# Layer 2's edge products in float32r parts, the parts made by ACT and DVE, and the x rows of the destinations no longer copied: a graph network kernel

## The chip, the cores and the metric

One core of a Trainium2 chip. The metric is the time of one execution on the device in microseconds; the median of three runs of the kernel before is 3638.66 us (3636.65 to 3649.99). The engines are named as in the profile: PE (matrix products; PEld is its weight load), DVE (elementwise, scans, statistics), ACT (activations and copies), POOL (issues the indirect DMAs) and SP (issues the plain DMAs).

## The reference, cut to what matters

100,000 nodes of 128 channels, 25,000 edges sorted by destination.

```python
h = maximum(_layernorm(x), 0)
xn = _bn(h, g0, be0)
h = _bn(relu(_gcn_conv(xn, src, dst, edge_weight, W1, b1)), g1, be1)        # 128 -> 256
h = _bn(relu(agg(h) @ Wrel2 + brel2 + h @ Wroot2), g2, be2)                  # 256 -> 256
h = _bn(relu(agg(h) @ Wrel3 + brel3 + h @ Wroot3), g3, be3)                  # 256 -> 128
out = x + h
# agg(h) = segment_sum(edge_weight[:, None] * h[src], dst); _bn: mean and variance over all nodes
```

## The kernel before, in words

Everything is float32. Five phases run one after another with a barrier between them: norm (layer norm, first moments), l1, l2, l3 (one layer each), out (last batch norm, turn to rows, add x). In each phase a **dense stream** takes all nodes in 98 tiles of 1024 and an **edge stream** takes the edges in 49 chunks of 512. The dense stream computes every node as if it had no incoming edge. For the nodes that do have one, the edge stream computes the true value, and in the out phase those rows are written over the dense rows by indirect DMAs from POOL.

`pipeline` writes out the order of the work on each engine. The phase is cut into turns, four to a round. In a turn each engine goes once through the streams in the order in which `side_by_side` got them. A stage with lag L works in turn T on unit T - L of its stream. The dense stream has a unit in each turn, the edge stream in every second turn, so one **period** is two turns: two tiles and one chunk. Each engine executes its instructions strictly in that order and stops at a semaphore that isn't there yet.

In l2 the order of the streams is `[splitting, edge_layer, dense]`.

- **Splitting** (L1039 to L1057, DVE alone, lag `late` = 8 tiles). A dense tile in float32 is cut into a float32r **top** (L1053, a cast) and a **rest** (L1055, the tile minus the top), four halves of 128x512 each, into buffers for two tiles. It waits for the products of the tile two before, because those read the same buffer.
- **Dense** (L997 to L1036). PE makes four outputs of 128x512 for a tile; each is a sum of six float32r products: top weights with top, top weights with rest, rest weights with top, for two blocks of channels (L1011). Two PSUM banks take turns, so PE starts output u only when ACT has read output u - 2 with its Relu (L1023). DVE then takes the statistics (L1034). Lag 9.
- **Edges** (`edge_layer`, L1063 on). Their stages have lags in chunks: turning the gathered rows 1, source products 2, messages and scan 3, `rel` (the aggregated sums times Wrel2, L1219) 4, `dst` (the destination's own values times Wroot2, L1240, added into the same bank) 5. `rel` and `dst` are four float32 products each. In a turn PE goes through table(0), dst, table(1), turn, source, rel of its chunks and then the dense products of its tile. None of these stages needs a result that another engine makes in the same turn for the same chunk ahead of it, except the second half of table, which uses ACT's copy of the first.

Also in l2, POOL gathers 512 rows of x per chunk (L1175), SP stores them in `x_dst`, and in out SP loads them again for the add (L1562). In l2 and l3 the dense stream starts eight turns after the edge stream.

The lines of the order that the prediction follows, on PE in `dst` and in the split (before):

```python
terms = [(wfold[n][:, k, mc], hd_in[:, j, k, :]) for k in range(kb)]   # dst, float32
...
i2, j2 = before(i, j, 2, NS)
wait_use(dve, mm[j2], i2, per)          # parts: all four outputs of tile t-2
...
splitting, dense = dense_layer(ph, 2, 2, 2, h1, h2, ps)
side_by_side(ph, DI, [splitting, edge_layer(ph, 2, ps, ES), dense], ...)
```

Of the kernel before, what the change touches and what calls it, by code (L numbers as in the profile page):

```python
# [31 lines left out]
P = 128  # L32
# [73 lines left out]
def pipeline(eng, rounds, streams, total=None):  # L106
# [7 lines left out]
    most = max(slots for slots, _ in streams)  # L114
    extra = max(-(-lag // slots) for slots, stages in streams for lag, _ in stages)

    def round_(i):
        for turn in range(most):
            for slots, stages in streams:
# [8 lines left out]
    peeled = min(extra + 1, rounds)  # L128
# [14 lines left out]
def side_by_side(ph, rounds, works, total=None, last={}):  # L143
# [4 lines left out]
    def run(eng, name):  # L148
        parts = [w[name](eng) for w in works if name in w]
        if parts:  # L150
            pipeline(eng, rounds, [(slots, stages) for slots, stages, _ in parts], total)
            for _, _, end in parts:
                if end:
                    end()
# [29 lines left out]
def build(nc, x, src, dst, ew, prm, out):  # L184
# [29 lines left out]
    x_dst = dram("x_dst", (EC, P, EG, C))  # L214
# [18 lines left out]
    with keep:  # L233
# [5 lines left out]
        zero_row = sb("zero_row", [P, 2 * TC])  # L239
# [4 lines left out]
        wparts = [sb(f"wroot2_{n}", [C, 2, H1], FR) for n in ("top", "rest")]  # L244
        bias = [None] + [sb(f"bias{n}", [C, k]) for n, k in ((1, 2), (2, 2), (3, 1))]
# [12 lines left out]
        ones = sb("ones", [P, 128])  # L258
# [3 lines left out]
        moments = sb("moments0", [C, TC])  # L262
# [6 lines left out]
        wroot[2], wfold[1] = front_sb("wroot2", [C, 2, H1]), front_sb("w1_fold", [C, 1, H1])  # L269
        mval = front_sb("map_values", [P, ET, 2])  # L270
# [5 lines left out]
                    for key, n in (("map", 1), ("rows", ES), ("x", ES), ("out", 1))}  # L276
# [4 lines left out]
        with Phase(nc, "setup") as ph:  # L281
# [16 lines left out]
            above, count = ph.sb("above", [1, EI, DI - 1]), ph.sb("rounds", [1, 5, EI])  # L298
            pst, pst2, pst3, pst4 = ph.pb("ps", 1), ph.pb("ps2", 1), ph.pb("ps3", 1), ph.pb("ps4", 5)
# [64 lines left out]
            def _(pool):  # L364
# [9 lines left out]
                pool.iota(pos_t[:, :], pattern=[[P, ET]], base=0, channel_multiplier=1).then_inc(cst, 1)  # L374
# [101 lines left out]
        def norm_rows(ph, stored):  # L476
# [7 lines left out]
            sm, df, q, ve, nm, rs, nb = (ph.sb(f"ln_{n}", [P, LS, G]) for n in ("sum", "dif", "q", "ve", "nmean", "rstd", "nbias"))  # L484
            ps = ph.pb("ln_ps", 1)
# [18 lines left out]
            def vector(dve):  # L504
# [13 lines left out]
                def pair_steps(a):  # L518
# [3 lines left out]
                    part = slice(a, a + 2)  # L522
                    bits = lambda t: t[:, part, :].bitcast(I32)
                    v, y, t = ve[:, part, :], rs[:, part, :], df[:, part, :]
                    todo = [
                        lambda: [dve.tensor_tensor(sm[:, part, :], bs[:, part, :, 1], bs[:, part, :, 4], ALU.add),
                                 dve.tensor_tensor(df[:, part, :], bs[:, part, :, 1], bs[:, part, :, 4], ALU.subtract),
                                 dve.tensor_tensor(q[:, part, :], bs[:, part, :, 2], bs[:, part, :, 5], ALU.add)],
                        lambda: [dve.tensor_scalar(nm[:, part, :], sm[:, part, :], -0.5, None, ALU.mult),
                                 dve.tensor_scalar(q[:, part, :], q[:, part, :], 1.0 / C, EPS, ALU.mult, ALU.add),  # L530
                                 dve.scalar_tensor_tensor(df[:, part, :], df[:, part, :], 0.25, df[:, part, :], ALU.mult, ALU.mult)],
# [1085 lines left out]
```

## Time and profile before

| what | value |
|---|---|
| median of three runs | 3638.66 us |
| the profiled execution | 3627.83 us, its span 3626.0 us |
| PE busy | 3006.6 us (83%) |
| DVE, ACT, POOL busy | 2409.7, 1847.7, 1390.9 us |
| DMA | 1193.40 MB, mean 329 GB/s |

The busy shares are averages over five phases with different limits, so they are to be read phase by phase. A PE busy for 100% of a stretch has no gap in it. A float32 product of 128x512 stands in the trace as two records. The float32r product stands as one; its recorded duration overlaps that of the next, so the distance between starts is what it takes.

### The profile page before, as it was taken

Reading aid. Unit: us, or ns where it says so; the run is one execution under the profiler, and the core shown is the slowest. Engines: PE = TensorE matmul, PEld = TensorE weight load, DVE = VectorE, ACT = ScalarE, POOL = GpSimd, SP = SyncE. Lnnn points to the kernel's source line nnn. Section 1 sums busy time; section 2 is a strip of 40 time slices with the busy share of each in tenths; the row PEclk is TensorE's granted clock in tenths of the full one; section 3 lists DMA queues with packets and bytes.
Section 4 is the critical chain, followed back from the end, with each engine's and each line's share of the span. In section 5 each row is a group of like instructions: output and inputs, shape, how many; then the busy total and the mean of one; then the engine's idle time right before and its main releaser. Section 6 shows DMA issues by size and latency. Waiting matters only on the chain. (4 is left out here: it accounts for less than half of the span.)

```text
span 3626.0 us, 49573 instructions
## 1 busy us (share of the span) xinstructions
PE 3006.6 (83%) x11465; PEld 1795.8 (50%) x11465; DVE 2409.7 (66%) x5287; ACT 1847.7 (51%) x3090; POOL 1390.9 (38%) x1390
## 2 busy tenths in 40 slices
PE   3666599998988499999999999699999999555553
PEld 2665344454544266666666666444444444343432
DVE  6887478887878488898888889634444444433332
ACT  4998366666666255555555555234444444233332
POOL 1657555555552433333333332032222221044353
PEclk9999799999999699999999999899999999655555
DMA  5998588998987699999999999599999999799997
GB/s 199 346 345 282 173 301 303 323 323 299 329 300 289 186 362 359 366 363 360 364 366 357 360 359 359 184 309 353 358 358 356 349 363 348 276 415 416 416 416 277
DMA packets 387814, 1193.40 MB, mean 329 GB/s; under 512 B 61095, under 2 KB 133912, under 8 KB 337570
## 3 DMA queue, kind: packets, MB, share of 16 engines
q1 hardware_dynamic: 336912, 1101.10, 80.4%
q0 software_dynamic: 47040, 90.56, 10.8%
q10 hardware_dynamic: 3794, 1.03, 0.1%
q8 instruction: 19, 0.31, 0.0%
q14 instruction: 49, 0.40, 0.0%
HBM read 664.34 MB, written 528.12 MB: 329 GB/s over the span
## 5 line engine op out<-in xcount | busy, mean ns | idle before, releaser
L1168 POOL DMA_INDIRECT l_ed_gathered<-agg_rows,pos_cols x392 | 409.5, 1045 | 740.2 <-PE l_ps L1203 445.1
L1023 ACT ACTIVATE l_dn_ho<-l_ps,bias_fold 128x512 f32<-128x512 f32 x588 | 404.1, 687 | 424.7 <-PE l_ps L1011 424.7
L1034 DVE BATCH_NORM_STATS2 bn_stats_all<-l_dn_ho 128x512 f32 (+1 forms) x588 | 370.4, 677 | 81.7 <-ACT l_dn_ho L1023 81.7
L1175 POOL DMA_INDIRECT l_ed_x_rows<-in_x,dst_cols x196 | 191.5, 977 | 583.5 <-DMA x_dst<-l_ed_x_rows 538.1
L673 PE MATMUL l_ps<-l_dn_columns,w_fold 128*128 128x512 f32 x784 | 387.3, 619 | 27.9 <-ACT l_dn_ho L708 27.8
L1548 PE MATMUL out_ps<-ident,out_od_hi 128*128 128x128 f32 x784 | 192.8, 428 | 193.4 <-ACT out_od_hi L1536 193.4
L1011 PE MATMUL l_ps<-l_dn_hi,wroot_fold 128*128 128x512 f32 x784 | 344.7, 592 | 0.9 <-DMA l_dn_hi<-h_dense 0.9
L1527 POOL DMA_INDIRECT out<-out_rows_dst,out_cols x196 | 187.6, 957 | 375.4 <-DMA out<-out_od_ot 314.7
L1011 PE MATMUL l_ps<-l_dn_top,wroot_top 128*128 128x512 f32 x784 | 329.5, 420 | 0.0
L1300 DVE BATCH_NORM_STATS2 bn_stats_all<-l_ed_ho 128x512 f32 (+1 forms) x147 | 96.7, 685 | 342.2 <-ACT l_ed_ho L1352 342.2
L786 POOL DMA_INDIRECT l_ed_src_rows<-h_rows,src_cols x196 | 203.5, 1038 | 291.8 <-PE l_ps L868 226.6
L1011 PE MATMUL l_ps<-l_dn_rest,wroot_top 128*128 128x512 f32 x784 | 309.7, 395 | 0.0
L1011 PE MATMUL l_ps<-l_dn_top,wroot_rest 128*128 128x512 f32 x784 | 309.7, 395 | 0.0
L585 ACT ACTIVATE norm_ln_ho<-norm_ln_x,norm_ln_nbias,norm_ln_rstd 128x128 f32<-128x128 f32 x784 | 301.8, 479 | 0.0
L708 ACT ACTIVATE l_dn_ho<-l_ps,bias_fold 128x512 f32<-128x512 f32 x392 | 261.4, 694 | 76.2 <-PE l_ps L673 74.7
L597 PE MATMUL norm_ln_ps<-norm_ln_ho 128*128 128x130 f32 x1568 | 203.3, 283 | 116.7 <-ACT norm_ln_ho L585 116.7
L1240 PE MATMUL l_ps<-l_ed_hd,wroot_fold 128*128 128x512 f32 x588 | 293.4, 622 | 0.0
L1562 DVE TENSOR_TENSOR out_od_ot<-out_ps,out_od_xt 128x512 f32<-128x512 f32 x196 | 135.6, 692 | 230.5 <-PE out_ps L1548 225.7
L1055 DVE TENSOR_TENSOR l_dn_rest<-l_dn_hi,l_dn_top 128x512 fp32r<-128x512 f32 x392 | 278.3, 710 | 13.4
L1548 PEld LDWEIGHTS out_ps<-ident,out_od_hi 128*128 128x128 f32 x784 | 153.7, 224 | 232.9 <-ACT out_od_hi L1536 149.3
L1352 ACT ACTIVATE l_ed_ho<-l_ps,bias_fold 128x512 f32<-128x512 f32 x147 | 101.3, 689 | 316.3 <-PE l_ps L1240 316.3
L627 POOL DMA_INDIRECT h_rows<-map_values,out_cols x196 | 188.0, 959 | 172.6 <-issue 160.3
(214 smaller groups left out, 5664.8 us busy)
## 6 DMA issues: line engine op xcount, KB each, us to landing
h_dense<-l_dn_ho SPq DMA_DIRECT2D x196, 1024.0 KB, 11.2
l_dn_hi<-h_dense SPq DMA_DIRECT2D x196, 1024.0 KB, 9.9
l_dn_rows<-h_rows SPq DMA_DIRECT2D x98, 520.0 KB, 6.5
h_rows<-norm_ln_ho SPq DMA_DIRECT2D x97, 520.0 KB, 4.2
h_dst<-l_ed_ho SPq DMA_DIRECT2D x98, 512.0 KB, 4.3
l_ed_hd<-h_dst SPq DMA_DIRECT2D x98, 512.0 KB
h_dense<-l_dn_ho SPq DMA_DIRECT2D x98, 512.0 KB, 9.8
out_od_hi<-h_dense SPq DMA_DIRECT2D x98, 512.0 KB, 14.5
```

The costliest lines, as they stand in the source:

```text
L585: ins = act.activation(ho[:, j, g, 0:C], xt[:, j, g, :], ACT.Relu, bias=nb[:, j, g:g + 1], scale=rs[:, j, g:g + 1])
L597: ins = pe.matmul(ps[:, 0, 0:TC], ho[0:rows, j, g, 0:C], ho[0:rows, j, g, :], start=first and g == 0, stop=final and g == G - 1, skip_grou ...
L673: pe.matmul(ps[:, 2 + u % 2, 0:CW], wfold[1][:, 0, m * C:(m + 1) * C], hc[:, j % 2, c * CW:(c + 1) * CW], start=True, stop=True).then_inc( ...
L708: act.activation(ho[:, j, m, c * CW:(c + 1) * CW], ps[:, 2 + u % 2, 0:CW], ACT.Relu, bias=bfold[1][:, m:m + 1]).then_inc(rl[j], 1)
L786: pool.indirect_dma_start(to[:, j, g, :], None, h0[0:N, :], bass.IndirectOffsetOnAxis(ap=idx[:, t:t + 1], axis=0)).then_inc(gat[j], 16)
L1011: ins = pe.matmul(o, a, b, start=t == 0, stop=t == len(terms) - 1)
L1023: act.activation(ho[:, j, m, c * CW:(c + 1) * CW], ps[:, u % 2, 0:CW], ACT.Relu, bias=bf[:, m:m + 1]).then_inc(rl[j], 1)
L1034: dve.bn_stats(stats[:, m, (i * NS + j) * CH + c, :], ho[:, j, m, c * CW:(c + 1) * CW]).then_inc(st[j], 1)
L1055: dve.tensor_tensor(rest[:, j % 2, k, cc], x_u, top_u.bitcast(FP), ALU.subtract).then_inc(spl[j], 1)
L1168: pool.indirect_dma_start(tg[:, j, g, :], None, tab[n - 1][:, :], bass.IndirectOffsetOnAxis(ap=pos_c[:, t:t + 1], axis=0)).then_inc(gat[j] ...
L1240: ins = pe.matmul(o, a, b, start=False, stop=t == len(terms) - 1, skip_group_check=n == 2)
L1548: ins = pe.transpose(ps[0:P, bank0 + (j % 2) * banks + b, g * C:(g + 1) * C], hi[:, j, e:e + P], ident[:, :])
```

## The change

1. **Edge products of l2.** `rel` and `dst` use three float32r products for each float32 one. ACT makes the tops (`sum_top`, `hd_top`), DVE the rests (`sum_rest`, and `hd_rest` in place in the loaded tile). The tops have one buffer. `sum_*` stand at the lag of `rel`, `hd_*` at the lag of `dst`. The load of the destination's values moves one chunk earlier. After l1 two more instructions split Wrel2.
2. **Dense split of l2.** The tops are made by ACT, the rests by DVE in place, both at lag `late + 1`; products and Relu move to `late + 2`.
3. **Start of l2 and l3.** A dense work with `late` gets its first eight tiles in every second turn from the start of the phase on.
4. **x rows.** No gather of x by destination, no `x_dst`. The edge rows of the last batch norm are made relative to the value that the dense stream used, and the scatter in out adds to the rows that the dense stream has stored.
5. **Tables.** The rows of a chunk are stored so that each partition writes four rows next to each other (`(k p g) c`), with the positions numbered to match.
6. **norm.** The small DVE steps of the layer norm keep their intermediates in PSUM; 20 instructions for two tiles in place of 19.

```diff
@@ pipeline
+                    if late and isinstance(i, int) and i * slots + j - lag < late:
+                        tile, odd = divmod(i * slots + j - lag + late, 2)
+                        if odd or tile < 0:
+                            continue
+                        at, slot = divmod(tile, slots)
@@ dense_layer
-            ahead = late + split
+            ahead = late + 2 * split
...
+            def scalar_split(act):
+                def tops(i, j):
+                    wait_use(act, got[j], i, 16)
+                    i2, j2 = before(i, j, 2, NS)
+                    wait_use(act, mm[j2], i2, per)
+                    for u, k, cc in halves():
+                        act.activation(top[:, j % 2, k, cc], hi[:, j, k, cc], ACT.Copy).then_inc(tp[j], 1)
+                return NS, [(late + 1, tops)], None
+
+                def rests(i, j):
+                    for u, k, cc in halves():
+                        wait_use(dve, tp[j], i, kb * CH, u + 1)
+                        dve.tensor_tensor(rest[:, j, k, cc], hi[:, j, k, cc], top[:, j % 2, k, cc].bitcast(FP), ALU.subtract).then_inc(spl[j], 1)
+                return NS, [(late + 1, rests)], None
@@ edge_layer, tensor
+                def thirds(parts, top, rest, k, m):
+                    mc = slice(m * C, (m + 1) * C)
+                    return [(w[:, k, mc], b[:, k, :]) for w, b in ((parts[0], top), (parts[0], rest), (parts[1], top))]
...
-                            wait_use(pe, scn[j], i, kb, k + 1)
-                            ins = pe.matmul(ps[:, BD + m, 0:CW], wrel[n][:, k, m * C:(m + 1) * C], se[:, j, k, :],
-                                            start=k == 0, stop=k == kb - 1)
+                            wait_use(pe, s_rs[j], i, kb, k + 1)
+                            for t, (a, b) in enumerate(thirds(wrel_parts, s_top, s_rest, k, m)):
+                                ins = pe.matmul(ps[:, BD + m, 0:CW], a, b, start=k == 0 and t == 0, stop=k == kb - 1 and t == 2)
...
                     if n == 3:
                         wait_use(pe, scn[j], i, kb)
+                    else:
+                        wait_use(pe, d_rs[j], i, kb)
...
+                            terms = [x for k in range(kb) for x in thirds(wparts, d_top, d_rest[:, j], k, m)]
@@ edge_layer, vector
+                def hd_rest(i, j):
+                    for k in range(kb):
+                        wait_use(dve, d_tp[j], i, kb, k + 1)
+                        dve.tensor_tensor(d_rest[:, j, k, :], hd_in[:, j, k, :], d_top[:, k, :].bitcast(FP), ALU.subtract).then_inc(d_rs[j], 1)
+
+                stages = [(l_rel, sum_rest), (l_dst, hd_rest)] if n == 2 else []
@@ edge_layer, scalar
+                def hd_top(i, j):
+                    i1, j1 = before(i, j, 1, slots)
+                    wait_use(act, in_c[j], i, 32)
+                    wait_use(act, mm_d[j1], i1, mb)
+                    for k in range(kb):
+                        act.activation(d_top[:, k, :], hd_in[:, j, k, :], ACT.Copy).then_inc(d_tp[j], 1)
+
-                stages = [(l_dst, table_out(0))] if n < 3 else []
+                stages = [(l_rel, sum_top), (l_dst, hd_top), (l_dst, table_out(0))] if n < 3 else []
@@ edge_layer, gpsimd
-                        if n == 2:
-                            wait_use(pool, x_out[j], i - 1, 16)
-                            pool.sem_inc(gate, 1)
-                            for g in range(EG):
-                                t = k * EG + g
-                                pool.indirect_dma_start(xr[:, j, g * C:(g + 1) * C], None, x[:, :],
-                                                        bass.IndirectOffsetOnAxis(ap=dst_c[:, t:t + 1], axis=0)).then_inc(x_in[j], 16)
@@ output, gpsimd
-                                                    rows_dst[0:rows, t, :], None).then_inc(gathered["out"][0], 16)
+                                                    rows_dst[0:rows, t, :], None, compute_op=ALU.add).then_inc(gathered["out"][0], 16)
```

## Rows read from the trace of the kernel before

**Rows 1.** The page of the whole execution, its first line.

```profile
span 3626.0 us, 49573 instructions
```

**Rows 2.** Windows: norm, start and body of l2, l3, out.

```profile
48.00:356.00 308.00, 203.32 (x1568) 184.69 (x1568) 266.39 (x1687) 303.04 (x785) 180.77 (x189) 1.00 0.94 326
1195.00:1246.00 51.00, 17.78 (x37) 8.40 (x37) 13.49 (x22) 8.82 (x13) 30.56 (x32) 0.56 0.64 182
1246.00:2318.00 1072.00, 1072.00 (x3978) 687.14 (x3977) 939.95 (x1542) 564.76 (x867) 361.00 (x360) 1.00 0.99 355
2350.00:3110.00 760.00, 745.14 (x2008) 338.57 (x2009) 333.11 (x441) 298.67 (x440) 209.40 (x196) 0.99 0.99 346
3130.00:3600.00 470.00, 247.18 (x980) 188.91 (x980) 169.33 (x245) 161.30 (x147) 176.28 (x185) 0.50 1.02 408
```

**Rows 3.** PE in order of time, one chunk and two tiles of l2 (start, duration, count).

```profile
1898.89 0.60 PE L1254 MATMUL l_ps<-ident,l_ed_rel 128*128 128x128 f32 x4
1899.42 0.38 PE L1235 MATMUL l_ps<-l_ed_mask,ones_row 1*128 1x512 bf16 x1
1899.73 1.99 PE L1240 MATMUL l_ps<-l_ed_hd,wroot_fold 128*128 128x512 f32 x4
1904.66 1.88 PE L1208 MATMUL l_ps<-l_ed_hs,w 128*128 128x512 f32 x4
1906.38 3.60 PE L1219 MATMUL l_ps<-l_ed_sum,wrel 128*128 128x512 f32 x8
1910.50 0.40 PE L1011 MATMUL l_ps<-l_dn_top,wroot_top 128*128 128x512 f32 x1
1916.10 0.40 PE L1011 MATMUL l_ps<-l_dn_top,wroot_top 128*128 128x512 f32 x1
1921.00 0.60 PE L1254 MATMUL l_ps<-ident,l_ed_rel 128*128 128x128 f32 x4
```

**Rows 4.** ACT in l2: two moments in order of time, then one group of copies.

```profile
1921.20 0.69 ACT L1023 ACTIVATE l_dn_ho<-l_ps,bias_fold 128x512 f32<-128x512 f32 x1 [0.71 <-PE l_ps L1011]
1929.27 1.51 ACT L1327 ACTIVATE l_ed_xa<-l_ed_ho_src,bn_shift,bn_scale 128x512 f32<-128x512 f32 x2
L1341 ACT ACTIVATE l_ed_rows<-l_ps 128x512 f32<-128x512 f32 x89 | 52.2, 587 | 0.0
```

**Rows 5.** DVE in l2: a rest and the next cast, then the casts' group.

```profile
1925.92 0.69 DVE L1055 TENSOR_TENSOR l_dn_rest<-l_dn_hi,l_dn_top 128x512 fp32r<-128x512 f32 x1
1926.53 0.42 DVE L1053 CAST l_dn_top<-l_dn_hi 128x512 fp32r<-128x512 f32 x1
L1053 DVE CAST l_dn_top<-l_dn_hi 128x512 fp32r<-128x512 f32 x360 | 161.1, 448 | 5.1 <-PE l_ps L1011 4.9
```

**Rows 6.** PE in stage l1, in order of time, after its three longest idle stretches.

```profile
465.86 1.09 PE L833 MATMUL l_ps<-ident,l_ed_coef 128*128 128x128 f32 x4 [3.69 <-DVE l_ed_dst L934]
466.74 6.04 PE L673 MATMUL l_ps<-l_dn_columns,w_fold 128*128 128x512 f32 x8
...
608.27 1.09 PE L833 MATMUL l_ps<-ident,l_ed_coef 128*128 128x128 f32 x4 [4.88 <-DVE l_ed_dst L934]
609.14 5.00 PE L673 MATMUL l_ps<-l_dn_columns,w_fold 128*128 128x512 f32 x8
...
824.73 1.09 PE L833 MATMUL l_ps<-ident,l_ed_coef 128*128 128x128 f32 x4 [5.41 <-DVE l_ed_dst L934]
825.61 5.80 PE L673 MATMUL l_ps<-l_dn_columns,w_fold 128*128 128x512 f32 x8
```

**Rows 7.** 1 us after the last of them (third from the end: PEclk).

```profile
825.00:826.00 1.00, 1.00 (x5) 0.95 (x4) 0.97 (x3) 0.00 (x0) 0.91 (x1) 0.50 1.07 435
```

**Rows 8.** Waits in stage l1: total us, times, longest.

```profile
PE l_ps L833 <- DVE l_ed_dst L934: 29.5, 10, 5.4
```

**Rows 9.** POOL at the start of l2, one gather of x rows.

```profile
1216.20 0.94 POOL L1175 DMA_INDIRECT l_ed_x_rows<-in_x,dst_cols  x1 [0.30 <-issue]
```

**Rows 10.** DMA issues: count, KB each, median us to landing.

```profile
out_oe_xt<-x_dst SPq DMA_DIRECT2D x49, 256.0 KB, 12.6
```

More of the change, by code:

```diff
@@ L148, in run @@
     def run(eng, name):
[L149 removed]
+        parts = [(w, w[name](eng)) for w in works if name in w]
         if parts:
[L151 to L152 removed]
+            pipeline(eng, rounds, [(slots, stages, w.get("late", 0)) for w, (slots, stages, _) in parts], total)
+            for _, (_, _, end) in parts:
                 if end:
@@ L244, in build @@
         wparts = [sb(f"wroot2_{n}", [C, 2, H1], FR) for n in ("top", "rest")]
+        wrel_parts = [sb(f"wrel2_{n}", [C, 2, H1], FR) for n in ("top", "rest")]
         bias = [None] + [sb(f"bias{n}", [C, k]) for n, k in ((1, 2), (2, 2), (3, 1))]
@@ L275, in build @@
         gathered = {key: [keep.enter_context(nc.semaphore(f"sw_{key}{j}")) for j in range(n)]
-                    for key, n in (("map", 1), ("rows", ES), ("x", ES), ("out", 1))}
+                    for key, n in (("map", 1), ("rows", ES), ("out", 1))}
         stood = [0] * ES
@@ L1102, in edge_layer @@
                 inv = ph.sb("ed_inv", [C, slots, CW])
+                s_top, s_rest, d_top = (ph.sb(f"ed_{x}", [C, kb, CW], FR) for x in ("sum_top", "sum_rest", "hd_top"))
+                d_rest = hd_in.bitcast(FR)
+                s_tp, s_rs, d_tp, d_rs = (ph.slots(f"ed_{x}", slots) for x in ("sum_top", "sum_rest", "hd_top", "hd_rest"))
                 ag = ph.sb("ed_rel", [C, slots, 2, CW])
                 tb = ph.sb("ed_rows", [P, slots, EG, kb * C])
-                xr, x_in, x_out = ph.sb("ed_x_rows", [P, slots, EG * C]), gathered["x"], ph.slots("ed_x_stored", slots)
-                tiles = tab[n][0:EP, :].rearrange("(t g p) c -> t p g c", p=P, g=EG)
+                tiles = tab[n][0:EP, :].rearrange("(t p g) c -> t p g c", p=P, g=EG)
                 halves = kb
@@ L1535, in affine @@
                     wait_use(act, got[j], i, 16)
-                    act.activation(hi[:, j, :], hi[:, j, :], ACT.Identity, bias=sft[3][:, 0:1], scale=sca[3][:, 0:1]).then_inc(aff[j], 1)
+                    act.activation(hi[:, j, :], hi[:, j, :], ACT.Identity, bias=(sft[3] if dense else above_quiet)[:, 0:1], scale=sca[3][:, 0:1]).then_inc(aff[j], 1)
                 return slots, [(0, affine)], None
@@ L1561, in add @@
                         rows = ot[:, j, part, :] if dense else rows_dst[:, bass.ds((i * slots + j) * groups, groups), :]
-                        dve.tensor_tensor(rows, ps[0:P, bank0 + (j % 2) * banks + b, 0:gb * C].rearrange("p (g c) -> p g c", g=gb),
-                                          xt[:, j, part, :], ALU.add).then_inc(sm[j], 1)
+                        turned = ps[0:P, bank0 + (j % 2) * banks + b, 0:gb * C].rearrange("p (g c) -> p g c", g=gb)
+                        if dense:
+                            ins = dve.tensor_tensor(rows, turned, xt[:, j, part, :], ALU.add)
+                        else:
+                            ins = dve.tensor_copy(rows, turned)
+                        ins.then_inc(sm[j], 1)
                 return slots, [(0, add)], None
```

127 lines of the change are left out of this document (66 added, 61 removed).

## The prediction

> **What bounds the kernel now.** I read the page first: the execution took 3627.83 us, its span is 3626.0 us [rows 1], and the 1.8 us around it stay. The median of the runs is 3638.66, so a sum made on the profiled execution is moved up by 10.8 us at the end. PE is busy for 83%, but that is an average, so I went to the windows by phase [rows 2]. In the body of l2 PE is busy for 1072.00 of 1072.00 us at full clock; in l3 for 745 of 760. There PE sets the time, though the DMA share also reads 0.99. Norm is bound by ACT (303 of 308 us, DVE 266). In out PE is half idle, its clock is at 0.50, and the DMA share is 1.02 at 408 GB/s: transfers set the time there. The start of l2, 51 us, has PE busy for 17.8 us.
>
> Then the order of time on PE in l2 [rows 3], as l2 is what the change rewrites. The same point (table, L1254) comes at 1898.89 and at 1921.00: a period of one chunk and two tiles takes 22.11 us, without a gap. The reader is to see what each piece takes. A dense tile is 24 float32r products, and the same point one tile on is 5.60 us later (1910.50 to 1916.10), so 0.233 us each. A float32 product is two records; the four records from 1904.66 last until 1906.38, so 0.86 us each.
>
> **Part 1, the products.** Three float32r products take 0.70 us where one float32 takes 0.86. A chunk has 8: 8 x 0.16 = 1.26 us less, PE's work per period 20.85 us. If nothing else happened, 49 x 1.26 = 62 us less.
>
> **Part 2, who makes the parts, and in which turn.** This is where I expect the time to go. I followed the waits in the written order. In turn T the first thing on ACT is `tops` of tile t, and it waits for all products of tile t-2. These are the last thing that PE does in turn T-1. So ACT can't begin before PE has ended its turn. Behind `tops` in ACT's queue stand `sum_top` and `hd_top`; on DVE stand `rests`, `sum_rest` and `hd_rest`. PE's own turn begins with table(0) and then `dst`, which now waits for `hd_rest` of the same turn. PE idles while eight tops and eight rests are made. Before, the split stood in the same place, but no edge product waited for it.
>
> The chain in microseconds, from the end of PE's turn as zero:
> - ACT reads the last output of tile t-2: it started 0.20 after PE's next piece began (1921.20 against 1921.00) and takes 0.69 [rows 3, 4], so 0.89.
> - A copy of 128x512 by ACT: no row has one out of SBUF without operands. From PSUM it takes 0.587; out of SBUF with scale and bias 0.80, and two back to back 1.51, so 0.71 each [rows 4]. I take 0.55 each back to back, between 0.50 (0.587 less the overlap of 0.09 that the pair shows) and 0.71. The first top is there at 1.45.
> - DVE takes 0.61 for each rest back to back (1925.92 to 1926.53) [rows 5] and follows ACT: 1.50 + 8 x 0.61 + 0.08 = 6.46. ACT itself would be done at 0.89 + 8 x 0.55 = 5.3, so DVE is the later one.
> - PE begins `dst` at 6.5; table(0) covers 0.53 (1898.89 to 1899.42) [rows 3]. **Idle: 6.0 us in every turn with a chunk.** Bounds: 5.4 (ACT at 0.50 and rests 0.55 apart) and 6.9 (ACT at 0.71, DVE one rest behind).
>
> The Trainium skill, page "ScalarE: Activation LUTs", section "What ACT_TABLE_LOAD costs", gives 186 ns + 0.833 ns for each element without pointer operands and an overlap of 93 ns back to back. As an estimate from that page a copy is 0.61 us alone and 0.52 in a row, and the idle time would come out at 5.9 instead of 6.0. Its figure with two pointers, 0.80, is what the trace has.
>
> In the turn without a chunk PE begins the products of tile t-1 at once. ACT has the old Relu until 0.89, four tops until 3.09 and only then the first Relu of this tile, until 3.8. PE has two banks and wants the first back after two outputs, at 2.80: 1.0 us idle (0.8 to 1.6 with ACT at 0.50 and 0.71).
>
> **The clock.** Stage l1 shows what such a gap does. After idle stretches of 3.69, 4.88 and 5.41 us the granted clock is at 0.50 of full, that is 1.2 GHz [rows 6, 7], and eight records of L673 took 6.04, 5.00 and 5.80 us where eight such records take 3.60 [rows 3]; the four before them took 1.09 where 0.60 is usual. That is 2.9, 1.9 and 2.7 us lost after a gap. A gap of 6.0 us is longer than all three, so I add 2.5 us a period (0 if the clock should stay up, 2.9 at most).
>
> A period then costs -1.26 + 6.0 + 1.0 + 2.5 = +8.2 us, 30.3 in place of 22.1. Times 49 chunks: **+402 us**. Bounds: -1.26 + 5.4 + 0.8 + 0 = +4.9, so +240; -1.26 + 6.9 + 1.6 + 2.9 = +10.1, so +495. What the longer period covers: DVE's work falls by eight casts of 0.448 [rows 5] and grows by four rests, so it is no bound by its sum.
>
> **Part 3, the starts.** Before the first dense product of l2 PE is busy for only 17.8 of 51 us [rows 2]; POOL issues there eight indirect DMAs a chunk, each 0.94 + 0.30 us [rows 9], of which four go, and four dense tiles now fall into that stretch. At full use it would give up to four tiles, 22 us, and some of the POOL time, 16 x 1.25 = 20 us for four chunks. As the new ACT and DVE chain begins there too, I take -20 (0 to -40). In l3 PE idles 15 us in all, and part of it is the first load: -5 (0 to -12).
>
> **Part 4, the x rows.** The gathers in l2 are not on the path (PE never waits). In out, 49 loads of 256 KB go [rows 10], 12.8 MB, at 408 GB/s 31 us [rows 2]. The adding scatter has to read the 12.8 MB it adds to, another 31 us if it moves like a load. No row shows an adding DMA: between -31 (the read costs nothing) and +40 (twice the read, and a slower tail behind the last stores). I take -10, nearer to the middle.
>
> **Parts 5 and 6.** Fewer and longer table descriptors can only shorten PE's waits in l1, 29.5 us in all [rows 8]: -5 (0 to -15). Norm: DVE has 42 us of room behind ACT [rows 2] and one small instruction more in 20: 0 (-5 to +25 if PSUM operands slow them beyond this room). Two more weight instructions after l1: +1.
>
> **Sum.** 3627.8 + 402 - 20 - 5 - 10 - 5 + 1 = 3991 for the profiled execution; with 10.8 on top 4002, which I round down to 3990, as the first and last chunks of l2 have only part of the pattern.
>
> **Rivals.**
> - *The chain, but the clock stays up.* For it: the clock also stays at 1.00 over shorter gaps (ten waits make the 29.5 us [rows 8], and three of them alone make 14). Against it: the new gap is longer than those after which the clock fell. 402 - 49 x 2.5 = 280; time 3870.
> - *No chain: faster.* By sums everything fits into 20.85 us a period. From the 1072 us of the body, 48.5 periods: DVE 19.4 - 8 x 0.448 + 4 x 0.61 = 18.3, ACT 11.6 + 12 x 0.55 = 18.2 [rows 2, 5]. If ACT came to `hd_top` before PE came to `dst`, PE would stay the bound: 3639 - 62 - 20 - 5 - 10 - 5 = 3537. It is decided by whether `tops` waits at the end of PE's turn. Against it: with two top buffers the wait for tile t-2 can't be met earlier in the written order.
> - *The adding scatter is slow.* For it: nothing in the trace shows its rate, and out is bound by transfers. If each of the 196 takes POOL's and the queue's time twice, the last dozen behind the dense stores add 15 us and the transfers 31: 3990 + 10 + 46 = 4046.
>
> **How the numbers follow.** About 0.5% is what a measurement can tell from no change. Chain with the clock falling 0.66, of which the slow scatter is 0.10; chain with the clock up 0.20; no chain 0.09 (faster); the chain half hidden, so that gains and losses cancel, 0.05, split around zero. Predicted: 3990. The likeliest case by itself spans 3900 to 4100. The range reaches down to the case with the clock up, 3820 with its shorter gap, and up to 4100. Faster 0.10, same 0.02, slower 0.88.
>
> **What would show it.** In the trace after, L1235 (the mask product that opens `dst`) waits about 6 us for DVE's `hd_rest` once a chunk, some 290 us in all; L1011 waits about 1 us for ACT's Relu in every second turn; PEclk in l2 falls below 0.9; the period is near 30 us and l2 lasts about 380 us longer; the mean of ACT's new copies is 0.55 to 0.62. The forecast is wrong if PE is still busy all through l2, if ACT's `tops` start before PE's turn has ended, or if out is longer than 470 us by more than 40.

## The result and the profile after

The changed kernel takes 4022.27 us (median of 8 runs, 4014.99 to 4027.87) against 3639.07 us of the kernel before on the same chip: ratio 1.105, 95% interval 1.1032 to 1.1068. It is slower, as forecast (3990, range 3820 to 4100).

The page of the changed kernel, its span (3626.0 in [rows 1]), the busy times, and the granted clock in the 40 slices:

```profile
span 4019.0 us, 50117 instructions
...
PE 3076.2 (77%) x11857; PEld 1930.3 (48%) x11857; DVE 2359.0 (59%) x5143; ACT 2142.2 (53%) x3678; POOL 1354.0 (34%) x1194
...
PEclk9997999999978888888888888888999999855555
```

The clock reads 8 in the slices of l2, where it was at 1.00 before [rows 2]. For the stages I take as marks the statistics' last step (one DVE instruction at the end of l1, l2 and l3):

| stage, us | before | after | difference |
|---|---|---|---|
| norm and l1 | 1167.5 | 1164.8 | -2.7 |
| l2 | 1156.2 | 1531.2 | +375.0 |
| l3 | 788.9 | 786.4 | -2.5 |
| out, with the tail | 513.4 | 536.6 | +23.2 |

So nearly all of it is in l2. (Norm and l1 together took 1151.5 to 1171.4 us in the runs below, none of which edits them, so the -2.7 is within what repeats.) Windows of the body of l2 and of out (the columns of [rows 2]):

```profile
1240.00:2690.00 1450.00, 1127.60 (x4286) 808.17 (x4285) 879.51 (x1337) 843.51 (x1428) 214.99 (x176) 0.86 0.77 243
3500.00:3980.00 480.00, 244.15 (x973) 186.94 (x974) 167.31 (x242) 160.49 (x146) 280.38 (x180) 0.50 1.09 370
```

PE was busy for all of the body before, it is now for 1128 of 1450 us. No other engine is busier than that, and the DMA share fell from 0.99 to 0.77: no engine and no queue became the bound by its sum. Next the waits in l2 (1250 to 2650: engine and line <- what ended the wait: us in all, times, longest). L1252 is the mask product that opens `dst`:

```profile
PE l_ps L1252 <- issue: 164.7, 28, 6.9
PE l_ps L1252 <- DVE l_ed_hd L1331: 113.7, 19, 6.0
PE l_ps L1023 <- ACT l_dn_ho L1035: 28.4, 44, 0.9
```

47 waits of 5.9 us make 278 us. The profile names DVE as what ended 19 of them and nothing for the other 28; the order of time shows what DVE does just before. PE in order of time, one period (table(0) at 2022.58 to table(0) at 2053.12, 30.54 us; before [rows 3] it was 22.11):

```profile
2018.64 0.39 PE L1023 MATMUL l_ps<-l_dn_top,wroot_rest 128*128 128x512 f32 x1
2019.67 0.50 PE L1023 MATMUL l_ps<-l_dn_top,wroot_top 128*128 128x512 f32 x1 [0.64 <-ACT l_dn_ho L1035]
2020.01 0.39 PE L1023 MATMUL l_ps<-l_dn_hi,wroot_top 128*128 128x512 f32 x1
...
2022.58 0.60 PE L1273 MATMUL l_ps<-ident,l_ed_rel 128*128 128x128 f32 x4
2029.02 0.58 PE L1252 MATMUL l_ps<-l_ed_mask,ones_row 1*128 1x512 bf16 x1 [5.85 <-issue]
2029.53 0.79 PE L1259 MATMUL l_ps<-l_ed_hd_top,wroot_top 128*128 128x512 f32 x1
...
2030.55 0.63 PE L1259 MATMUL l_ps<-l_ed_hd_top,wroot_rest 128*128 128x512 f32 x1
2030.97 0.63 PE L1259 MATMUL l_ps<-l_ed_hd_top,wroot_top 128*128 128x512 f32 x1
...
2035.65 0.60 PE L1273 MATMUL l_ps<-ident,l_ed_rel 128*128 128x128 f32 x4
2036.09 0.60 PE L1198 MATMUL l_ps<-ident,l_ed_gathered 128*128 128x128 f32 x4
2036.53 1.88 PE L1219 MATMUL l_ps<-l_ed_hs,w 128*128 128x512 f32 x4
2037.84 0.80 PE L1235 MATMUL l_ps<-l_ed_sum_top,wrel_top 128*128 128x512 f32 x1
```

And what ACT and DVE do in that gap:

```profile
2022.78 0.69 ACT L1035 ACTIVATE l_dn_ho<-l_ps,bias_fold 128x512 f32<-128x512 f32 x1 [0.71 <-PE l_ps L1023]
2023.36 2.18 ACT L1067 ACTIVATE l_dn_top<-l_dn_hi 128x512 fp32r<-128x512 f32 x4
2025.44 1.14 ACT L1391 ACTIVATE l_ed_sum_top<-l_ed_sum 128x512 fp32r<-128x512 f32 x2
2026.48 1.14 ACT L1398 ACTIVATE l_ed_hd_top<-l_ed_hd 128x512 fp32r<-128x512 f32 x2
...
2024.01 2.50 DVE L1075 TENSOR_TENSOR l_dn_hi<-l_dn_hi,l_dn_top 128x512 fp32r<-128x512 f32 x4 [1.61 <-ACT l_dn_top L1067]
2026.43 1.28 DVE L1326 TENSOR_TENSOR l_ed_sum_rest<-l_ed_sum,l_ed_sum_top 128x512 fp32r<-128x512 f32 x2
2027.63 1.28 DVE L1331 TENSOR_TENSOR l_ed_hd<-l_ed_hd,l_ed_hd_top 128x512 fp32r<-128x512 f32 x2
```

This is the chain of the prediction, link by link. ACT ends its last Relu and makes eight tops (four dense, two of the sums, two of the destinations), DVE follows with eight rests, 0.61 us each, the last of them ends at 2028.91, and PE begins at 2029.02. Then the float32r products of `dst` run 0.43 us apart, where they take 0.233 at full clock; from the second product of L1235 on (2038.48, 2038.71) the distance is 0.23 again.

How long the low clock lasts differs from chunk to chunk. Another period of the same kernel, with a gap of the same length (mask, then the transposes behind `dst`):

```profile
2090.26 0.58 PE L1252 MATMUL l_ps<-l_ed_mask,ones_row 1*128 1x512 bf16 x1 [5.84 <-issue]
...
2095.45 0.60 PE L1273 MATMUL l_ps<-ident,l_ed_rel 128*128 128x128 f32 x4
```

That is 5.19 us for mask and `dst`, against 6.63 in the period above (2029.02 to 2035.65); the mean of 48 chunks is 6.21. So the period shown is one of the long ones: forty periods, from 1358.08 to 2565.19, have a mean of 30.18 us.

### The profile page after: what moved, and what is told of

It reads as the page before. It is cut to its first block and busy times, and to the rows that moved or that the text cites. A ratio compares the mean times of both kernels' runs of the same rounds, so it can differ in the third digit from the quotient of the medians.

```text
span 4019.0 us, 50117 instructions
## 1 busy us (share of the span) xinstructions
PE 3076.2 (77%) x11857; PEld 1930.3 (48%) x11857; DVE 2359.0 (59%) x5143; ACT 2142.2 (53%) x3678; POOL 1354.0 (34%) x1194
## 3 DMA queue, kind: packets, MB, share of 16 engines
q10 hardware_dynamic: 3794, 1.03, 0.1%
## 5 line engine op out<-in xcount | busy, mean ns | idle before, releaser
L1186 POOL DMA_INDIRECT l_ed_gathered<-agg_rows,pos_cols x392 | 444.1, 1133 | 1853.1 <-PE l_ps L1198 1049.2
L1572 POOL DMA_INDIRECT out<-out_rows_dst,out_cols x196 | 305.2, 1557 | 283.7 <-DMA out<-out_od_ot 188.7
L1075 DVE TENSOR_TENSOR l_dn_hi<-l_dn_hi,l_dn_top 128x512 fp32r<-128x512 f32 x392 | 244.9, 687 | 253.3 <-ACT l_dn_top L1067 253.3
L1023 PE MATMUL l_ps<-l_dn_hi,wroot_fold 128*128 128x512 f32 x784 | 349.3, 598 | 18.1 <-DMA l_dn_hi<-h_dense 18.1
L1023 PE MATMUL l_ps<-l_dn_top,wroot_top 128*128 128x512 f32 x784 | 316.9, 404 | 51.4 <-ACT l_dn_ho L1035 29.1
L1023 PE MATMUL l_ps<-l_dn_hi,wroot_top 128*128 128x512 f32 x784 | 311.2, 397 | 0.0
L1023 PE MATMUL l_ps<-l_dn_top,wroot_rest 128*128 128x512 f32 x784 | 311.0, 397 | 0.0
L1252 PE MATMUL l_ps<-l_ed_mask,ones_row 1*128 1x512 bf16 x147 | 75.5, 514 | 286.5 <-issue 172.8
L609 PEld LDWEIGHTS norm_ln_ps<-norm_ln_ho 128*128 128x128 f32 x1568 | 185.3, 192 | 137.4 <-ACT norm_ln_ho L597 137.4
L1023 PEld LDWEIGHTS l_ps<-l_dn_hi,wroot_fold 128*128 128x128 f32 x784 | 150.0, 192 | 208.6 <-issue 183.5
```

Source lines behind the costliest of these rows:

```text
L609: ins = pe.matmul(ps[:, 0, 0:TC], ho[0:rows, j, g, 0:C], ho[0:rows, j, g, :], start=first and g == 0, stop=final and g == G - 1, skip_grou ...
L1023: ins = pe.matmul(o, a, b, start=t == 0, stop=t == len(terms) - 1)
L1075: dve.tensor_tensor(rest[:, j, k, cc], hi[:, j, k, cc], top[:, j % 2, k, cc].bitcast(FP), ALU.subtract).then_inc(spl[j], 1)
L1186: pool.indirect_dma_start(tg[:, j, g, :], None, tab[n - 1][:, :], bass.IndirectOffsetOnAxis(ap=pos_c[:, t:t + 1], axis=0)).then_inc(gat[j] ...
L1572: pool.indirect_dma_start(out[:, :], bass.IndirectOffsetOnAxis(ap=out_c[0:rows, t:t + 1], axis=0), rows_dst[0:rows, t, :], None, compute_o ...
```

## Experiments

Each kernel is the changed one with the edit shown; ratios are to the kernel before. "l2" is the length of the stage between the same two marks.

**The chain.** Is it the order of the work that costs the 5.9 us, or the work itself?

```diff
@@ edge_layer, scalar and vector: hd_top and hd_rest one chunk earlier, behind the Relus and statistics
-stages = [(l_rel, sum_rest), (l_dst, hd_rest)]         # vector
+stages = [(l_rel, sum_rest)]
-stages = [(l_rel, sum_top), (l_dst, hd_top), (l_dst, table_out(0))]
+stages = [(l_rel, sum_top), (l_dst, table_out(0))]
+stages += [(l_dst, table_out(1)), (l_rel, hd_top)]      # scalar
+stages += [(l_rel, hd_rest)]                            # vector, behind statistics
@@ edge_layer, sync
-stages = [(l_src, load_source), (l_sum, load_rows), (l_rel, load_dst)]
+stages = [(l_src, load_source), (l_sum, load_rows), (l_sum if n == 2 else l_rel, load_dst)]
```

> The changed kernel with one thing moved: the parts of the destination's own values (hd_top on ACT, hd_rest on DVE) are made one chunk earlier, behind the chunk before in both queues, and their load one chunk earlier too, so that the products that need them come a whole period later. Nothing is left out; the work on every engine is the same. Theory (a chain inside one turn): the idle time of 5.9 us a chunk goes and with it the 3.2 us that the products lose at the lower clock; 49 x 9.1 = 446 us less than 4022, so 3576, the period near 21.5 us. Rival (ACT and DVE are short of time, wherever the parts are made): hardly any change, above 3950. Second rival (the transfers become the bound once PE is free): the period stops at 22 to 23 us, 3600 to 3660.

Measured 4009.19 us, ratio 1.1018 (1.0991 to 1.1045): a miss of 430 us. The gap ahead of the mask was gone (no wait of L1252 among PE's in l2), but others stood in its place. Waits in 1300 to 2600 of this kernel (SPq is the queue of plain DMAs):

```profile
DVE l_ed_hs L1293 <- DMA l_ed_inv<-row_inv_deg_src: 526.4, 43, 20.3
...
SPq L1152 <- PE l_ps L1259: 863.1, 44, 28.3
```

In the changed kernel the second row has 330.2 us, and the first does not appear among DVE's waits of this stretch. I had moved the load as well, and it now waits on SP for the products of the chunk two before, which PE makes in the same turn, with the source loads queued behind it. This run could not judge the chain, since it changed two things. The next one undoes the second diff only (the load stays at `l_rel`):

> As the run with the destination's parts made one chunk earlier, but the load of the destination's values stays where the change put it. In that run SP's load waited for the products of the same turn (dst of two chunks before), and behind it in SP's queue stood the source rows' loads: DVE then waited 526 us in l2 for l_ed_inv, where it waited 4.5 before. Nothing is left out. Theory (that new wait on SP took the gain of the move): with the load kept, the gap of 5.9 us and the slow clock behind it are gone, period 21.6 us, l2 near 1531 - 49 x 8.9 = 1095 us, total 3590. Rival (the source loads come late anyhow when the period is short, since the dense load ahead of them waits for products of the tile 11 before; DVE then bounds a period of 24 to 26): 3700 to 3800.

3631.16 us, ratio 0.9987 (0.9967 to 1.0007), l2 1141.8. With the same instructions as the changed kernel, in another order, 391 us are gone. The chain is shown to be the cause, including what it does to the clock. What is left are two places behind ACT's tops, each once in a period of 22.04 us. The first is the wait behind the dense tops:

```profile
1818.63 0.50 PE L1023 MATMUL l_ps<-l_dn_top,wroot_top 128*128 128x512 f32 x1 [0.64 <-ACT l_dn_ho L1035]
1840.66 0.50 PE L1023 MATMUL l_ps<-l_dn_top,wroot_top 128*128 128x512 f32 x1 [0.64 <-ACT l_dn_ho L1035]
```

The second carries no idle time in PE's rows. The transposes of table(1) begin 0.51 us after the last product of `dst`, where 0.23 is usual; the weight loads (PEld) show that they wait for ACT's copy of table(0), which stands in ACT's queue behind six tops and ends at 1826.02:

```profile
1825.57 0.40 PE L1259 MATMUL l_ps<-l_ed_hd_top,wroot_rest 128*128 128x512 f32 x1
1826.08 0.66 PE L1273 MATMUL l_ps<-ident,l_ed_rel 128*128 128x128 f32 x4
```
```profile
1825.45 0.57 ACT L1374 ACTIVATE l_ed_rows<-l_ps 128x512 f32<-128x512 f32 x1
```
```profile
1826.07 0.42 PEld L1273 LDWEIGHTS l_ps<-ident,l_ed_rel 128*128 128x128 f32 x4 [0.55 <-ACT l_ed_rows L1374]
```

The 3590 that were expected needed a shorter period; what the period is made of comes below.

**The clock.** PE gets useless work in the gap:

```diff
+if not isinstance(i, int) or (i + 1) * slots + j < units(slots):       # not in the last chunk
+    wait_use(pe, rl_s[j], i, 2, base=2)
+    for _ in range(24):
+        pe.matmul(ps[:, BS, 0:CW], wparts[0][:, 0, 0:C], ..., start=True, stop=True)
 wait_use(pe, d_rs[j], i, kb)
```

> The changed kernel with 24 products of 128x512 in float32r more in each chunk of l2, put on PE where it would wait for hd_rest; their result is overwritten unread. 24 x 0.233 = 5.6 us of work in a gap of 5.9. Nothing is left out. Theory (the gap lets the clock fall, and this costs 3.2 us a chunk): PE's clock stays at 1.00 in l2, the 13 products behind the gap take 3.4 us in place of 6.6, and the time falls by 49 x 3.2 = 157 us although PE does more: 3865. Rival (the products behind the gap are slow for another reason, such as their operands being written just before): the clock in the records rises, the time stays at 4020 or more.

3905.88 us, ratio 1.0733 (1.0704 to 1.0763). Windows of 1400 to 2400, this kernel, then the changed one:

```profile
1400.00:2400.00 1000.00, 962.83 (x4130) 721.88 (x4130) 670.61 (x1016) 643.49 (x1088) 158.88 (x144) 1.00 0.87 271
```
```profile
1400.00:2400.00 1000.00, 783.37 (x2987) 561.70 (x2985) 608.31 (x927) 586.81 (x993) 160.11 (x133) 0.86 0.80 247
```

With 24 more products a period PE is faster through the stage, l2 1410.1 in place of 1531.2: 121 us, or 2.5 us a period. It is the granted clock, 1.00 against 0.86, that gives this back. The wait left in front of the mask is 0.33 to 0.40 us, so the chain's length itself did not change. Mask, last product of `dst` and table(1) in this kernel:

```profile
2019.33 0.39 PE L1256 MATMUL l_ps<-l_ed_mask,ones_row 1*128 1x512 bf16 x1 [0.33 <-DVE l_ed_hd L1335]
...
2022.83 0.39 PE L1263 MATMUL l_ps<-l_ed_hd_top,wroot_rest 128*128 128x512 f32 x1
2023.06 0.60 PE L1277 MATMUL l_ps<-ident,l_ed_rel 128*128 128x128 f32 x4
```

Mask and `dst` take 3.73 us here, at full clock and without a wait for ACT's copy (that one is long done, since the gap comes before). The expectation missed by 41 us. It took 3.2 us a chunk, from 6.6 us behind the gap as in the long period shown; the mean of 6.21 less 3.73 is 2.5.

**Part 1 alone undone.** Edge products in float32 again, dense split as changed:

```diff
-for t, (a, b) in enumerate(thirds(wrel_parts, s_top, s_rest, k, m)): ...
+ins = pe.matmul(ps[:, BD + m, 0:CW], wrel[n][:, k, m * C:(m + 1) * C], se[:, j, k, :], ...)
-stages = [(l_rel, sum_top), (l_dst, hd_top), (l_dst, table_out(0))]
+stages = [(l_dst, table_out(0))]
```

> The changed kernel with part 1 alone undone: the edge products of l2 are float32 again, without parts. The dense split stays with ACT and DVE, starts, scatter and the rest stay as changed. Theory (it is the edge parts' chain that costs): the period is 22.1 + 0.8 us for the Relu behind the tops in every second turn = 22.9 in place of 30.5; 49 x 7.6 = 374 less than 4022, so 3648. Rival (the tops on ACT in the dense stream are what costs): stays above 3900.

3676.53 us, ratio 1.0106 (1.0072 to 1.0141), l2 1178.1. So part 1 carries 346 us of the loss. The expectation was 28 us lower, mostly since it took 30.5 us for every period of the changed kernel. The rest, parts 2 to 6 together, loses 37 us: l2 is 21.9 us longer than before and out 22.8. PE has a single kind of wait in l2 here, L1023 for ACT's Relu, 0.6 us long: the dense tops.

**The adding scatter.** The scatter stores; the adding is left out:

```diff
-rows_dst[0:rows, t, :], None, compute_op=ALU.add)
+rows_dst[0:rows, t, :], None)
```

> The changed kernel with the scatter of the last phase storing instead of adding, which leaves out the adding of the dense rows' value to the edge rows. Out took 521 us after the change and 496 before, although 12.8 MB of loads went. Theory (adding costs more than the load that it saves): out falls to 496 - 31 = 465, POOL's time for one scatter from 1.56 to 0.96 us: 4022 - 56 = 3966. Rival (the cost of out comes from elsewhere, the scatter is hidden behind the dense transfers): 4010 to 4022.

3960.22 us, ratio 1.0883 (1.0851 to 1.0915). The stage out takes 479.7 us in place of 536.6 (513.4 before). So the loads that went were worth 33.7 us, the adding costs 56.9, as expected. POOL's scatters in the stage out (line, count, busy us, mean ns, idle before), changed kernel, then this one (957 ns in the kernel before):

```profile
L1572 POOL DMA_INDIRECT out<-out_rows_dst,out_cols x196 | 305.2, 1557 | 283.7 <-DMA out<-out_od_ot 188.7 <-issue 94.6 <-DVE out_rows_dst L1611 0.3
```
```profile
L1572 POOL DMA_INDIRECT out<-out_rows_dst,out_cols x196 | 187.7, 958 | 342.0 <-DMA out<-out_od_ot 281.1 <-issue 60.9
```

POOL still has 284 us of idle time in the stage, so it is no bound by its sum. Windows of out, changed kernel, then this one:

```profile
3500.00:3919.00 419.00, 213.57 (x851) 163.53 (x852) 146.56 (x212) 140.75 (x128) 244.48 (x157) 0.50 1.09 370
```
```profile
3500.00:3919.00 419.00, 237.93 (x948) 182.11 (x948) 162.87 (x236) 155.96 (x142) 168.59 (x176) 0.50 1.03 415
```

While the dense stream runs, the rate is 370 in place of 415 GB/s. The tail behind it grows too: from the issue of the last dense store to the end it is 37.3 us (3981.76 to 4019.05) in place of 26.8 (3934.30 to 3961.05), as POOL issues its last scatters 1.86 us apart and not 1.26. So some 10 us of the 57 are tail, and some 46 come before it, where the rate is lower. The Trainium skill, page "Collectives: The Full Stack", section "The bandwidth ceiling: the fold count and why AG ≠ RS ≠ AR", says of a collective's ring that the adding transfer needs two source reads and that this halves the rate. One extra read of the 12.8 MB would be 31 us at the 408 GB/s of [rows 2]; the run shows more, so the second read alone does not explain it here, and what the rest is stays open.

**The early start.** Part 3 undone:

```diff
-scalar=scalar, vector=vector, late=late)
+scalar=scalar, vector=vector)
-scalar=scalar_split, late=late), work)
+scalar=scalar_split), work)
```

> The changed kernel with part 3 alone undone: in l2 and l3 the dense tiles start eight turns after the edges again. Nothing is left out. From the traces l2 took 1156 us before and 1531 after; the chain of 30.54 us a period explains 49 x 8.4 = 413, so the start should have given about 35 us back, in l3 about 2.5. Theory (the early start is worth 20 to 40 us in l2): 4045 to 4060. Rival (the chain is a bit shorter in the first periods and the start gives nothing): 4022.

4043.92 us, ratio 1.1103 (1.1064 to 1.1143), 22 us more than the changed kernel in the medians; in the profiled executions l2 is 10.6 us longer, l3 4.0, and the stages ahead of them, which the edit does not touch, 6.6. So I put the gain of part 3 at some 15 us.

**The wait behind the dense tops.** On the own-turn kernel with the load kept: tops between the Relus of the turn, rests at the end of DVE's turn.

```diff
-return NS, [(ahead, relu)], None
+return NS, [(ahead, relu(0, 1)), (late + 1, tops(0, 2)), (ahead, relu(1, 2)), (late + 1, tops(2, 4)), (ahead, relu(2, per))], None
-return NS, [(ahead + 1, statistics)], end
+return NS, [(ahead + 1, statistics)] + ([(late + 1, rests)] if split else []), end
```

> As the run with the load kept, and the dense tops on ACT no longer stand in one block ahead of the Relus: the order is Relu, two tops, Relu, two tops, two Relus; the rests on DVE come last in a turn, behind the statistics. Nothing is left out. Theory (the second term of the forecast, 0.8 us in every turn without a chunk, is the block of tops ahead of the first Relu): PE's wait for ACT's Relu goes, 46 x 0.8 = 37 us less than the run with the load kept, near 3550. Rival (the rests now come too late for PE at the start of the next turn): a wait of L1023 for DVE of 0.3 to 1 us a turn, no gain or a loss up to 60 us.

3964.68 us, ratio 1.0903 (1.0867 to 1.094): a clear miss. The wait for the tops was gone and one for the rests came, 1300 to 2200:

```profile
PE l_ps L1023 <- DVE l_dn_hi L1070: 167.7, 29, 7.4
...
DVE l_ed_hs L1293 <- DMA l_ed_inv<-row_inv_deg_src: 109.7, 29, 5.3
```

DVE works in order: in a turn with a chunk it stands for the source values' load, then runs messages, scan and statistics, and only then makes the rests that PE needs at the end of the same turn. With that load one chunk earlier:

```diff
-stages = [(l_src, load_source), (l_sum, load_rows), (l_rel, load_dst)]
+stages = [(l_turn if n == 2 else l_src, load_source), (l_sum, load_rows), (l_rel, load_dst)]
```

> As the interleaved run, and SP issues the load of the source values and of l_ed_inv one chunk earlier. Nothing is left out. Theory (in the runs with a short period DVE waits 5 to 10 us a chunk for l_ed_inv, because SP issues it only when the dense load ahead has got its buffer): the wait goes; where it was hidden the time stays within 10 us of the interleaved run, where it bounded the period it falls by 49 x 1 to 3 us. Rival (the two buffers of the source values make the earlier load wait and hold up SP's queue behind it): slower by 50 us or more.

3759.96 us, ratio 1.0332 (1.0301 to 1.0363), l2 1267.3: 205 us less, more than the 50 to 150 expected. The late load, behind which the rests stood, was the larger part. PE still waits for rests, 65.0 us in 34 waits. So I kept the old place for tiles of a turn with a chunk and moved the tops in the others only (on the own-turn kernel with the load kept again):

```diff
+return NS, [(ahead, relu(0, 1)), (late + 1, tops_of(act, 1, 0, 2)), (ahead, relu(1, 2)),
+            (late + 1, tops_of(act, 1, 2, 4)), (ahead, relu(2, per))], None    # odd tiles
+return NS, [(late + 1, tops_of(act, 0, 0, 4))], None                           # even tiles, as before
```

> As the run with the load kept (l2 1142 us, total 3631), and only for the tiles whose parts are made in a turn without a chunk the order on ACT is Relu, two tops, Relu, two tops, two Relus, with DVE's rests behind the statistics. In turns with a chunk the tops stay first, since there the edge work needs DVE soon: in the interleaved run DVE's rests stood behind the wait for l_ed_inv and PE idled 5 to 7 us for them in the next turn. Nothing is left out. Theory (a block of tops ahead of the first Relu costs PE 0.6 to 0.8 us in each turn without a chunk): L1023's wait for ACT's Relu goes, 45 x 0.65 = 29 us: 3600. Rival (the transfers bound l2 at this period, DMA share 1.00 at 338 GB/s): 3625 to 3635.

3644.97 us, ratio 1.0014 (0.9998 to 1.003), l2 1152.1: neither the theory nor the rival. The 0.64 us wait is gone, and yet nothing is gained over the kernel with 3631.16. Putting the x rows back as they were before, on top of this:

```diff
+pool.indirect_dma_start(xr[:, j, g * C:(g + 1) * C], None, x[:, :], ...)          # gather in l2
+sp.dma_start(x_dst[i * slots + j].rearrange("p g c -> p (g c)"), xr[:, j, :])     # store in l2
+sp.dma_start(xt[:, j, :, :], x_dst[k]).then_inc(gx[j], 16)                         # load in out
-rows_dst[0:rows, t, :], None, compute_op=ALU.add)
+rows_dst[0:rows, t, :], None)
```

> As the run with the tops of every second tile between the Relus, and part 4 undone: x rows are gathered in l2, stored, loaded again in out, and the scatter stores instead of adding. Nothing is left out. Out took 513 us before, 536 with the adding scatter. Theory (adding costs 57 us, the load that it saved 33, and POOL and the queues have room for the gathers in l2): 23 us less than the run beside it: 3577. Rival (l2 is at the bound of its transfers, and 25.7 MB more in it cost up to 70 us at 355 GB/s): 3600 to 3650.

3640.88 us, ratio 1.0006 (0.9993 to 1.0019). In the profiled executions out is 24.0 us shorter (512.6) and l2 13.7 longer, so more than half of what out saves is lost again in l2; in the medians 4 us are left of it, which is within the noise. The 3577 expected was missed by 64 us, most of it already in the kernel underneath.

**What bounds l2 now?** Both kernels read a DMA share of 1.00 in l2, so I halved the bytes of each dense store there:

```diff
+if split:
+    sp.dma_start(h_out[i * NS + j, :, :, 0:W // 2], ho[:, j, :, 0:W // 2]).then_inc(sto[j], 16)
...
-dense_layer(ph, 3, 2, 1, h2, h3, ps)
+dense_layer(ph, 3, 2, 1, h1, h3, ps)
```

> The own-turn kernel with the load kept, and each dense store of l2 carries half its bytes (the other half of h2 is left out, and l3's dense stream reads h1 in its place, so the bytes that l3 loads stay the same). Against the 3631 us and the l2 stage of 1142 us of that kernel. Theory: its period of 22.0 us is set by transfers (7.4 MB a period at 338 GB/s, share 1.00) and not by PE (20.85 us of work and 0.64 behind the tops, 21.5). With 1 MB less the transfers need 19 us and PE is the bound: l2 shorter by 49 x 0.5 = 25 us, time 3606 (3598 to 3615). Rival: the 0.5 us are PE's own (a wait in the written order); then l2 stays at 1142 and the time at 3631 (within 7).

> The kernel with the odd tiles' tops between the Relus, and the same halved dense stores of l2 (half of h2 left out, l3's dense stream reads h1). Against the 3645 us and the l2 stage of 1152 us of that kernel. Its l2 starts with two gaps on PE of 16.4 and 7.5 us that the own-turn kernel doesn't have, and its body has 98% PE. Theory transfers: in the body 49 x 0.7 = 34 us go, and the gaps at the start shrink too, since they wait for dense tiles: 3590 to 3612. Rival, the written order: the gaps at the start stay and the body gains less than 10: 3635 to 3645.

The first: 3623.12 us, ratio 0.9967 (0.9949 to 0.9985), l2 1134.6. The second: 3620.20, ratio 0.9957 (0.9938 to 0.9975), l2 1129.4. Windows of 1450 to 2150, in this order: own turn, the same with halved stores; odd tops, the same with halved stores:

```profile
1450.00:2150.00 700.00, 675.43 (x2851) 488.64 (x2850) 570.94 (x884) 546.41 (x951) 180.60 (x128) 1.00 1.00 337
```
```profile
1450.00:2150.00 700.00, 675.99 (x2859) 491.54 (x2858) 580.08 (x888) 546.07 (x951) 129.91 (x128) 1.00 0.91 292
```
```profile
1450.00:2150.00 700.00, 683.60 (x2908) 500.53 (x2908) 583.32 (x904) 559.64 (x971) 205.31 (x132) 1.00 1.01 345
```
```profile
1450.00:2150.00 700.00, 696.05 (x2981) 514.30 (x2980) 601.23 (x928) 569.74 (x992) 151.02 (x132) 1.00 0.94 305
```

In the own-turn kernel PE's share does not move while the DMA share falls to 0.91, and the period stays at 22.0 us. Transfers did not set it, and my theory for that run fell (the 8 us come from outside this stretch). What set it is PE's own work of 20.85 us, as in the expectation, with 0.90 us lost behind the dense tops, where I had put 0.64, and 0.29 for table(1), which I had not seen. The kernel with the odd tops is different. In its body transfers do hold PE up (98% busy, 99.4% with fewer bytes, l2 22.7 us shorter). Its start has gaps that the bytes do not make, since they hardly change when the bytes go. PE with odd tops and halved stores, near the start of l2:

```profile
1248.89 0.76 PE L1026 MATMUL l_ps<-l_dn_top,wroot_top 128*128 128x512 f32 x1 [14.53 <-issue]
...
1287.31 0.76 PE L1026 MATMUL l_ps<-l_dn_top,wroot_top 128*128 128x512 f32 x1 [7.46 <-issue]
```

(16.36 and 7.46 us without the halving.) Which buffer or turn holds PE there I did not test.

That last kernel also has periods in which PE's rows show no idle time. One of them, PE in order of time:

```profile
1816.80 0.60 PE L1291 MATMUL l_ps<-ident,l_ed_rel 128*128 128x128 f32 x4
...
1820.83 0.40 PE L1277 MATMUL l_ps<-l_ed_hd_top,wroot_rest 128*128 128x512 f32 x1
1821.35 0.66 PE L1291 MATMUL l_ps<-ident,l_ed_rel 128*128 128x128 f32 x4
...
1837.95 0.60 PE L1291 MATMUL l_ps<-ident,l_ed_rel 128*128 128x128 f32 x4
```

Table(0) to table(0) is 21.15 us, 0.96 under the 22.11 of [rows 3]. Table(1) begins 0.52 us after the last product of `dst` and not 0.23, and once more its weight load waits 0.55 us for ACT's copy. It is not the change from a float32r product to a float32 transpose: that takes 0.23 us in the filled kernel (2022.83 to 2023.06 above), and 0.23 also at table(0), which follows a dense float32r product, in this kernel and in the changed one. Without this wait PE's own work is 20.86 us a period. With 0.90 behind the dense tops and 0.29 here it makes the 22.04 of the own-turn kernel.

## Why the prediction was right, term by term

- **Which gap, and why: right.** L1252 waits once a chunk for `hd_rest`, 278 us in all (some 290 forecast), since `tops` cannot begin before PE's turn has ended. Moving `hd_top` and `hd_rest` alone took 391 us away.
- **Its length: right.** 6.0 forecast, 5.85 to 5.98 measured. ACT's copies have a mean of 0.619 us and stand 0.52 apart back to back (0.55 taken); DVE's 0.61 was the term that set the end. As an estimate from the Trainium skill, page "ScalarE: Activation LUTs", section "What ACT_TABLE_LOAD costs", they would be 0.61 and 0.52; the trace agrees.
- **The Relu behind the tops: 1.0 forecast, 0.9 measured.** PE's wait is 0.64 us, and the products around it lose the rest: three starts in a row (2018.64, 2019.67, 2020.01) span 1.37 us in place of 0.47.
- **The clock: 2.5 forecast, 2.5 measured in the mean.** Mask and products of `dst` last 6.21 us in the mean of 48 chunks, and 3.73 in the filled kernel at full clock; filling the gap gave 121 us over 49 periods, 2.5 each as well. The rival with the clock up is out. That three stretches of l1 gave the mean so exactly is partly luck: single chunks lose 1.5 to 2.9 us. [rows 6] also leave out two idle stretches of l1 of the same kind, 4.55 us (at 415.99) and 3.91 (at 1042.33); the clock reads 0.50 behind those too (windows of 416.5 to 418.5 and 1042.5 to 1043.5), and 1.00 behind one of 2.53 us (544.8 to 546.0).
- **The products: -1.26 forecast, about -1.25 measured.** `dst` with its masks fell from 4.37 us (1899.42 in [rows 3] to the row below, kernel before) to 3.73, 0.16 for each of its four float32 products, and PE's own work a period from 22.11 to 20.86. That makes the 62 us forecast for part 1, but in the own-turn kernel the two places behind ACT's tops (0.90 and 0.29 us a period) take 58 of them back, which the rival "No chain: faster" (3537) left out; the kernel without the chain took 3631.

```profile
1903.79 0.60 PE L1254 MATMUL l_ps<-ident,l_ed_rel 128*128 128x128 f32 x4
```

- **The sum of l2: right.** For the period shown, 22.11 - 1.25 + 5.91 + 0.90 + 2.90 = 30.57 us; the trace has 30.54. The mean period is 30.18, the forecast had 30.3. The stage grew by 375 us where 402 - 20 was forecast.
- **The starts: -20 and -5 forecast, some -11 and -3 to -4 measured.** Within the bounds.
- **The x rows: -10 forecast, +23 measured, the largest miss in the sum.** The load that went gave 34 (31 forecast). The adding cost 57; taking the middle had put it at 21, with bounds of 0 and 71. The rival of a slow scatter (+46 for out) was not much nearer in size, but it had the two parts that the runs show: a longer tail (15 forecast, some 10 measured) and slower transfers (31 forecast, some 46 measured). The step that was too low is "I take -10, nearer to the middle".
- **Norm and l1: -5 and 0 forecast, -2.7 in all.** This stretch varies by 20 us between kernels that share its code, so it can't be told from zero. No run parted parts 5 and 6, so what each does stays open.

With what the runs showed the sum becomes 3627.8 + 49 x 8.07 - 11 - 3 + 23 - 3 = 4029 for the profiled execution (8.07 is 30.18 - 22.11); it took 4020.91. The 8 us between are of the size of the 12 by which I had rounded down: the first and last chunks of l2 have only part of the pattern (47 waits at the mask product, not 49).

## What to carry to other kernels

When a product is to be fed by a new preparation on other engines, look first at the turn in which that preparation runs: if it sits behind something that waits for the end of PE's last turn, its whole length becomes idle time on PE, and a second price comes with it when the clock falls. One unit of lag more took it away here at no cost that the runs show, but every load and every instruction queued behind the moved one must be followed too; two of the repairs here only moved the wait. Look also for starts that are a few tenths late without an idle row on PE: the rows of the weight loads name what they wait for.

## What was not expected of the hardware

- After gaps of the same length (5.84 and 5.85 us) mask and `dst` took 5.19 us in one chunk and 6.63 in another, against 3.73 at full clock.
- A wait of PE can leave no idle time in PE's own rows: table(1) begins 0.51 to 0.52 us after the last product, not 0.23, and only the weight load's row shows the 0.55 us wait for ACT.
- An adding indirect DMA of 128 rows holds POOL for 1557 ns, a storing one for 957 to 958, and the stage took 57 us more for 12.8 MB. The DMA share read 1.09 at 370 GB/s with adding and 1.03 at 415 GB/s with storing, in the same stretch of the changed kernel.
- A DMA share of 1.00 over a stage did not mean that transfers bound it: with one in seven bytes left out (7.4 MB a period, 1 of them gone) the share fell to 0.91 and the period did not move.
